# Routing weights to feature-major form by a DMA transpose instead of TensorE transposes

## The diff under test

SP issues one DMA transpose for each phase, in turn ROUTE[p] + 6, once alpha is written; it reads `al_bf` (128 x 256) and writes the two 128 x 128 blocks of `alT`. TensorE's two transposes and its waits around them go. ScalarE no longer copies from PSUM: in the same turn as before it waits for the DMA and sums `alT` from SBUF, its elementwise output going to a scratch tile. VectorE waits for the DMA and for the slot sums before it overwrites alpha.

```diff
@@ sync_program
     for J in range(NPH * ND):
         ph, j = divmod(J, ND)
+        if J - 6 in ROUTE:
+            p = ROUTE.index(J - 6)
+            sy.wait_ge(sem["ve_alpha"], p + 1)
+            sy.dma_start_transpose(
+                out=t.alT[:, 2 * p * 128:(2 * p + 2) * 128].rearrange("p (a n) -> p a n", a=2),
+                in_=t.al_bf.rearrange("p i s -> p (i s)")).then_inc(sem["ld_aT"], 16)
         for q in range(2, NPH):
             if NORM[q][2] == J:
                 transpose_xn(q)
@@ tensor_program, slots(p)
         mm.then_inc(sem["pe_slot"], 1)
-        pe.wait_ge(sem["se_hf"], p * 4 + 3)
-        if p in GH:
-            pe.wait_ge(sem["ve_gh"], GH.index(p) + 1)
-        for a in range(2):
-            mm = pe.transpose(Xb[1][:, a * 128:(a + 1) * 128],
-                              t.al_bf[:, 2 * a:2 * a + 2, :].rearrange("p a s -> p (a s)"),
-                              t.ident)
-        mm.then_inc(sem["pe_aT"], 1)
@@ tensor_program, hidden(p, jh)
             if p == 0:
                 pe.wait_ge(sem["ve_biash"], 1)
-            else:
-                pe.wait_ge(sem["se_aT"], p)
+            elif p - 1 in GH:
+                pe.wait_ge(sem["ve_gh"], GH.index(p - 1) + 1)
@@ vector_program, alpha(p)
         if p >= 1:
-            ve.wait_ge(sem["pe_aT"], p)
+            ve.wait_ge(sem["pe_slot"], p)
+            ve.wait_ge(sem["ld_aT"], 16 * p)
@@ scalar_program
-    def alpha_T(p):
-        se.wait_ge(sem["pe_aT"], p + 1)
-        se.activation(t.alT[:, 2 * p * 128:(2 * p + 2) * 128], Xb[1][:, 0:256], AF.Identity,
+    def alpha_sum(p):
+        se.wait_ge(sem["ld_aT"], 16 * (p + 1))
+        se.activation(t.al_sum, t.alT[:, 2 * p * 128:(2 * p + 2) * 128], AF.Identity,
                       accum_out=t.den_p[:, p:p + 1]).then_inc(sem["se_aT"], 1)
@@
             gates(ph, j)
             if J - 6 in ROUTE:
-                alpha_T(ROUTE.index(J - 6))
+                alpha_sum(ROUTE.index(J - 6))
@@ build_nc
+    t.al_sum = new("al_sum", [128, 256], BF16)[:]
```

More of the change, by code:

```diff
@@ L68 @@
     + [f"ld_wp{j}" for j in range(ND)]
-    + ["ld_x0", "ld_x1", "ld_xf0", "ld_xf1", "ld_xf2", "st_ys0", "st_ys1"]
+    + ["ld_x0", "ld_x1", "ld_xf0", "ld_xf1", "ld_xf2", "ld_aT", "st_ys0", "st_ys1"]
     + [f"ld_cw{i}" for i in range(2)] + ["ld_xw0", "ld_xw1", "ld_tw", "ld_fw", "ld_wqk", "ld_wv",
@@ L73 @@
     + [f"st_o{i}" for i in range(NXB)]
-    + ["pe_s0T", "pe_bh", "pe_xT", "pe_h", "pe_l", "pe_slot", "pe_aT", "pe_w", "pe_k", "pe_u",
+    + ["pe_s0T", "pe_bh", "pe_xT", "pe_h", "pe_l", "pe_slot", "pe_w", "pe_k", "pe_u",
        "pe_gh", "pe_den", "pe_siT", "pe_gi", "pe_snT", "pe_qk", "pe_sc", "pe_atT", "pe_v",
```

## The program it belongs to

```python
xn = _layernorm(x)
# layer part 1: gated recurrence over T
gate = sigmoid(xn @ Wp_w + bp_w); k = xn @ Wp_k + bp_k; u = xn @ Wu + bu
s = gate * (s * tanh(k_t) + u_t) + (1.0 - gate) * s      # step by step, ys = all s
y1 = ys @ Wo + bo
# layer part 2: slots
h = gelu(concat([xn, slot_mean]) @ w1 + b1)
route_logits = (h @ w2 + b2) / (abs(tau) + 0.1)
topk_vals, topk_idx = top_k(route_logits, 8)
alpha = (one_hot(topk_idx, 64) * softmax(topk_vals)[..., None]).sum(axis=-2)   # [T, 64]
slot_input = einsum('bts,btd->bsd', alpha, xn)
denom = alpha.sum(axis=1) + 1e-08
...                                                      # GRU, attention, LN over 64 slots
out = einsum('bts,bsd->btd', alpha, slot_values) @ wo + bo
return x + y1 + out
```

## Baseline

| | before |
|---|---|
| time, median of 3 runs | 1108.18 us (1107.2 to 1108.92) |
| profiled execution: time / span of slowest core | 1108.62 us / 1107.1 us |
| spans of the 8 cores | 1103.0 to 1107.1 us |
| granted TensorE clock, by core | 0.997 to 1.0 |
| PE busy | 1076.9 us, 97% |
| DVE busy | 642.3 us, 58% |
| ACT busy | 457.0 us, 41% |
| chain that ended last, PE's share | 88% |

### Its profile

How to read it: one execution, slowest core, us unless ns; L and a number is a source line. 1 busy time by engine, 2 the same in 40 slices (tenths; PEclk the granted TensorE clock), 3 DMA queues, 4 the chain that set the end, 5 groups by cost and what they waited for, 6 DMA issues and landing times.

```text
span 1107.1 us, 15708 instructions; the slowest of 8 cores (1103.0 to 1107.1 us)
## 1 busy us (share of the span) xinstructions
PE 1076.9 (97%) x5509; PEld 483.4 (44%) x5509; DVE 642.3 (58%) x1130; ACT 457.0 (41%) x691; POOL 21.4 (2%) x41
## 2 busy tenths in 40 slices
PE   3999999999999999999999999999999999999997
PEld 1454443444444444444444444444444444444443
DVE  3776756677666766775767676747567323323323
ACT  4256473774684584555565563633233000000000
POOL 1010000000000000000000000000000000000000
PEclk9999999999999999999999999999999999999999
DMA  8992209413528427528050517385893999999995
GB/s 167 209 218 51 103 17 210 113 55 103 153 39 190 115 77 152 152 41 189 1 152 1 152 15 177 61 131 101 128 166 130 320 334 324 331 320 323 326 326 216
DMA packets 98423, 176.79 MB, mean 160 GB/s; under 512 B 62343, under 2 KB 66859, under 8 KB 92587
## 3 DMA queue, kind: packets, MB, share of 16 engines
q1 hardware_dynamic: 80907, 111.62, 36.0%
q0 software_dynamic: 8224, 30.63, 17.6%
q10 hardware_dynamic: 9216, 33.56, 7.4%
HBM read 143.49 MB, written 48.23 MB: 173 GB/s over the span
## 4 chain that ended last, share of the span: by engine, by line
PE 88%; DMA 6%; ACT 2%; DVEq 1%; DVE 1%; issue 1%; SPq 1%; ACTq 0%; POOLq 0%
PE ps L351 52%; PE ps L568 20%; PE ps L328 9%; DMA sb_wp<-wp_pk 3%; DMA sb_x_sl<-x 3%; PE ps L575 2%; PE ps L289 1%; ACT sb_xn_tm L904 1%; ACT L19 1%; PE ps L338 1%; PE ps L404 1%; SPq L113 0%; DVEq L684 0%; PE ps L370 0%; PE ps L485 0%
## 5 line engine op out<-in xcount | busy, mean ns | idle before, releaser
L351 PE MATMUL ps<-sb_xn_f,sb_wp 128*128 128x512 bf16 x3072 | 682.8, 380 | 4.5 <-DVE sb_b_sb L682 2.7
L351 PEld LDWEIGHTS ps<-sb_xn_f,sb_wp 128*128 128x128 bf16 x3072 | 298.5, 98 | 362.8 <-issue 11.9
L679 DVE SCALAR_TENSOR_TENSOR sb_a_sb<-sb_g_sb,sb_s_sb 128x512 f32<-128x512 f32 x128 | 88.6, 693 | 180.4 <-ACT sb_s_sb L944 175.3
L875 DVE TENSOR_TENSOR sb_xo<-ps,sb_xo 128x1024 f32<-128x1024 f32 x64 | 75.4, 1220 | 168.9 <-PE ps L575 168.9
L941 ACT ACTIVATE sb_g_sb<-ps,sb_cols 128x512 f32<-128x512 f32 x128 | 87.6, 685 | 193.0 <-PE ps L351 192.5
L689 DVE TENSOR_TENSOR_SCAN sb_ys<-sb_a_sb,sb_ys,sb_b_sb 128x512 bf16<-128x512 f32 x120 | 154.1, 1284 | 9.0
L944 ACT ACTIVATE sb_s_sb<-ps,sb_cols 128x512 f32<-128x512 f32 x128 | 87.5, 684 | 105.1 <-PE ps L351 104.4
L568 PE MATMUL ps<-sb_Wo,sb_yo 128*128 128x512 bf16 x576 | 127.4, 379 | 0.0
L19 ACT ACT_TABLE_LOAD x95 | 121.9, 1283 | 2.8 <-PEq L1054 1.1
L328 PE MATMUL ps<-sb_xn_f,sb_w1t 128*128 128x512 bf16 x512 | 120.9, 379 | 0.0
L605 DVE BATCH_NORM_STATS2 sb_cols<-sb_x_sl 128x6 f32<-128x512 f32 x128 | 81.1, 675 | 51.0 <-DMA sb_x_sl<-x 51.0
(11 more groups left out here) (149 smaller groups left out, 281.8 us busy)
## 6 DMA issues: line engine op xcount, KB each, us to landing
sb_x_sl<-x SPq DMA_DIRECT2D x32, 1024.0 KB, 9.8
sb_xo<-x SPq DMA_DIRECT2D x32, 1024.0 KB, 31.1
out<-sb_xo ACTq DMA_DIRECT2D x64, 512.0 KB, 10.7
ys_out<-sb_ys SPq DMA_DIRECT2D x14, 1024.0 KB, 11.8
sb_yo<-ys_out SPq DMA_DIRECT2D x9, 1024.0 KB, 34.7
sb_wp<-wp_pk POOLq DMA_DIRECT2D x8, 768.0 KB, 11.1
sb_cw<-Whh_pk POOLq DMA_DIRECT2D x6, 1024.0 KB, 17.2
sb_ys<-ys_out SPq DMA_DIRECT2D x5, 1024.0 KB, 40.3
```

The lines of the kernel that those rows point to most:

```text
L351: mm = pe.matmul(W[w_bank(g)], t.wp[:, j].rearrange("p (c k m) -> p c k m", c=3, k=ND)[:, c, k], t.xn_f[:, ph % 3, k, :], start=(k == 0), ...
L679: ve.scalar_tensor_tensor(t.a_sb, t.g_sb[:, j % 2, :], -2.0, t.s2_sb[:, j % 2, :], ALU.mult, ALU.mult)
L875: ve.tensor_add(t.xo[n % NXB][:, i, :], t.pair[i], t.xo[n % NXB][:, i, :]).then_inc(sem["ve_add"], 1)
```

## Measured

Change in run time: +6.6%.

The changed kernel takes 1180.1 us (median of 6 runs, 1177.6 to 1187.6) against 1107.9 us before (6 runs): 1.0662 times as long, 95% interval 1.064 to 1.0685. The profiled execution took 1185.1 us; its slowest core, core 5, spans 1183.6 us. The forecast was 1148 us and at most 1166 us, so the direction was right and the size was not.

A forecast was written before the change was run, and what follows sets the result against it. It took TensorE, running matmuls back to back, as the bound. Stalls of 46 us less 2 us saved, set a little under that sum for shared slack, gave 1148 us, range 1118 to 1166.

The forecast's parts named there:

- the direction: The whole kernel: slower by over 0.2%, chance 0.90; within 0.2% 0.05, faster by over 0.2% 0.05.
- the main mechanism: ScalarE waits for alpha's DMA in six phases, holding up gates and gelu, so TensorE stalls: 46 us in all.
- What the change removes: Two 128-column transposes a phase on TensorE: about 0.12 us each phase, 2 us over 16 phases.
- The transpose queues behind SP's store and x load: At J = 72 alpha lands near 523.5 us behind a store taking about 11.8 us; without queueing, 516.
- the slowest store: Turn J = 24: the store of ys taking 22.2 us, for which a TensorE stall of 12 us was taken.
- The chain to TensorE: Behind ScalarE's copy: gates(J+1), table load, first gelu, 3.4 us; TensorE's next hidden group at J = 72 stalls 11 to 12 us.
- how long the queue holds the transpose, phase by phase: Stalls per turn: 12 us each at J = 24 and 72, 14 at 96, 8 for 48, 104 and 112 together.
- the other ten phases: Phases whose sum is not in turn 0: alpha ready before SP's next wait, transpose lands in time, no stall counted.
- neighbouring waits share slack: Across the stalls: neighbouring waits may share slack, so the forecast was set a little under the sum of its terms.

## Review

### Why the prediction had the direction and the main mechanism right and the size too small

The main cause of the 72 us: ScalarE waits, in its program order, for a small DMA that is issued late and then stands behind megabytes of other transfers, and TensorE runs out of work behind it. In the changed kernel TensorE stands 64.3 us in seven stalls and is busy 13.6 us longer on account of a lower clock behind them. With the same 16 DMA transposes issued at the same places but nobody on the path waiting for them, the kernel took 1108.9 us, as before; with only ScalarE's sum moved three turns later the changed kernel took 1123.8 us instead of 1180.1.

**What the change removes: right.** The forecast put the two transposes of a phase at 0.12 us of TensorE's time. In the timeline, from the start of the slot-sum matmuls to the next hidden group it is 1.11 us before (504.17 to 505.28) and 0.98 us after (492.68 to 493.66): 0.13 us a phase, 2 us in all.

**The transpose queues behind SP's store and x load: right at turn 72, not at turn 24.** The forecast was that the DMA would be issued right behind the store, 5 us after ScalarE was ready for it, and land with the store, near 12 us, and not in its own 3.3 us. At turn 72 it was issued 6.5 us after ScalarE began to wait and landed after 12.2 us; the store, issued 0.5 us before it, landed after 12.5 us. At turn 96 the landings were 16.7 and 17.0 us. With the transpose issued ahead of the load and the store, it landed after 6.7 us at turn 72 and 2.3 us at turn 96, ScalarE's wait at turn 72 was 0.95 us instead of 18.71, and the kernel took 1131.5 us. The Trainium skill (DMA: Bandwidth & Descriptors, Queues, rings and completion order) says that on each DMA engine the descriptors of one ring are consumed in ring order; the landings at these two turns agree. At turn 24 the forecast sized the stall by the slowest store, 22.2 us, and 22.6 us came. But with the transpose issued ahead of that store it still took 22.7 us: the number was near, and the store was not its cause.

**The chain to TensorE: right at four of the seven stalls.** From the landing to the next hidden group the forecast counted the gates, a table load and a gelu, 3.4 us, and a stall of 11 to 12 us at turn 72. Measured: 3.8 us from the sum's start (552.56 to 556.37) and a stall of 10.34 us. For turn 24 it had 12 us and 10.4 came. Turns 48 and 60 ran through the gelu too. At turns 96 and 104 it was a gate group that waited, for ScalarE's sigmoid right behind the sum, 1.2 us after the sum's start (727.06 to 728.29 at turn 96; 14 us forecast, 17.4 measured). At turn 112 it was the sum over alpha itself.

**The failed step: how long the queue holds the transpose, phase by phase.** The forecast gave turns 48, 104 and 112 together 8 us without a landing for any of them, and the other ten phases nothing, since "the transpose lands in time". Measured were 21.2 us for the three (10.1, 3.8 and 7.3), and 4.9 us for turn 60. The two great misses, turns 48 and 60, have one cause. GpSimd loads two blocks of weights just as the x load of turns 45 and 57 is under way, and the landing grows to 20.3 and 19.4 us. With those loads cut to one partition, the landings fell to 5.7 and 8.8 us, ScalarE's waits from 20.5 and 15.3 to 5.9 and 4.6 us, both stalls went and the kernel took 1166.8 us. The trace before the change had it to be read: the store that follows turn 47, issued at 337.6 us, landed after 19.8 us, and one half of the x load issued from 413 us after 20.2 us. The forecast looked only at what stands ahead on SP's own queue and left out the loads on GpSimd's. And "in time" was true of two of those ten phases only: in eight of them ScalarE waited 2.7 to 15.3 us, mostly within its slack.

The Trainium skill says of queues (same page and section) that each DMA engine takes turns between the queues it has work for, packet by packet. The landings with and without the weight loads, issued by GpSimd, fit that; no run here shows how the packets take turns.

**The step left out: the clock behind a stall.** The forecast counted a stall at its length. In the trace of the changed kernel the granted clock was 1.00 just before the stall of turn 24 and 0.50 in the four microseconds after it, which is 1.2 GHz instead of 2.4; the group of eight matmuls behind the stall took 3.57 us instead of 1.89, and four microseconds on the clock was 0.97. All seven stalls show it; before the change the same stretch (200 to 204 us) ran at 1.00. TensorE's busy time grew by 13.6 us in all, some 2 us a stall. With the two weight loads cut and the stalls of turns 48 and 60 gone, it was 4.5 us less (mean of six cores), again some 2 us a stall. The Trainium skill (TensorE: Matmul & The Clock Gate, What's actually happening) tells of a gate that halves the clock when TensorE has been idle and releases it with activity; the trace agrees with its two levels, 0.50 and 1.00.

**The budget.** 46 us of stalls were forecast and 64.3 us came; the lower clock was forecast at nothing, and the busy time grew by 13.6 us, with the 2 us that the change saves already taken off. Further waits changed by -1.4 us together. 64.3 + 13.6 - 1.4 is 76.5 us, the difference of the two slowest cores' spans (1183.6 - 1107.1); the difference of the medians is 72.2 us. The other miss is that the forecast, having added up 44 us, went below its own sum on the thought that neighbouring waits share slack. They did not: the seven stalls lie 56 to 173 us apart.

**What stays open.** Over the cores the spans of the changed kernel go from 1163.6 to 1183.6 us, before from 1103.0 to 1107.1. The stalls behind gelus add up to 23.9 us on core 6 and 35.8 us on core 5, so the landings differ by core; why was not tried. The cause of the 22.6 us at turn 24 was not isolated: an x load and two weight loads were in flight there as at turn 48, but no run took these weight loads away. No run held the clock up through a stall either; its part is read from busy times with and without stalls. And how much of the loss at turns 72, 96 and 104 is the late issue, and how much the queue behind it, was not separated: of ScalarE's waits of 18.7, 23.1 and 9.6 us there, 6.5, 6.3 and 5.0 us passed before the transpose was issued.

### What to carry to other kernels

A step moved from TensorE to a DMA is as fast as what stands ahead of it, on its own queue and on the others; look for the landing of the neighbours in that very turn, not for a median over the span. Place the waiter, not only the issue: an in-order engine that feeds TensorE should reach its wait for a DMA turns after the issue, and a small urgent transfer should be issued ahead of the large ones of its turn. Count a stall of TensorE at more than its length wherever the rows show the granted clock at half behind it.

### What the runs showed of the hardware that I had not expected

- A transpose of 64 KB took 2.3 us to land on an empty queue and up to 22.6 us behind an x load and a store with weight loads beside them; issued ahead of that store it still took 22.7 us.
- Sixteen more DMA transposes on a queue that is shared with loads, stores and 56 others moved the time by nothing that can be measured (1.000, 0.999 to 1.001).
- With four weight loads of 1 MB on GpSimd's queue cut to one partition, two transposes on SP's queue landed after 5.7 and 8.8 us instead of 20.3 and 19.4.
- Even the stall of 3.8 us at turn 104 was followed by a group at the lower clock (3.50 us for eight matmuls instead of 1.89).
